# Four transformer layers on one core: the first mixture of experts routed inside the attention before it

### What does the change do?

- The routing of mixture 0 moves into attention 0. A new class `Places` holds its tensors and steps. For batch b the steps hang on quads counted from 7 + 4b: statistics on DVE at its end and the reciprocal root on POOL (STATS, quad +0), normalising on ACT (+1), transposes into the free columns of the score banks, their copies by DVE inside `score`, logits on PE, and the pick of 6 by DVE (+2), choice, running counts and places (+3), gates (+4). Then come 12 scatters, 3 in each of the quads +5 to +8; each of the 3 waits for its own mark of progress in the quad (scores, values, transposes). A scatter writes 128 rows of 336 floats (token, gates, number of the token) straight to the row of expert and place in DRAM. Within the attention batches 0 to 5 are routed; of the scatters those of batches 0 to 4 and 4 of batch 5 are sent, and batch 6 is measured and normalised. The remaining 8 + 12 + 12 scatters and the routing of batches 6 and 7 stand at the start of the mixture's stage.
- Gone are the norm stage of the mixture, its table in DRAM, the routing of all tokens at once, and the sort by matmuls.
- The loop's gathers on POOL become plain loads on SP, one per expert, up to 8 ahead. An expert's region of DRAM has 2048 rows, of which the first 128 are read, and are blanked beforehand by SP during the attention (one more write of 64 x 128 rows of 1344 bytes). The number of the row to add to is read from the loaded row itself. POOL keeps only the adds, with the same waits.
- The shared expert moves out of the loop to before it, between the routing steps of batches 6 and 7.
- The loads of the experts' weights start with the mixture's block instead of its norm stage; router, tables and shared weights are loaded with the attention's weights.

```diff
+class Places:
+    FIRST, PER_BATCH, EARLY = 7, 4, 6
+    STATS, NORMED, TURNED, CHOSEN, RANKED, GATED, SENT = 0, 1, 2, 2, 3, 4, 5
...
+    def batch_at(self, q, step):
+        b, rest = divmod(q - step - self.FIRST, self.PER_BATCH)
+        last = self.EARLY if step <= self.NORMED else self.EARLY - 1
+        return b if rest == 0 and 0 <= b <= last else None
...
+    def send(self, pool, b, n):
+        t, k = b * QT + n // self.cfg.top, n % self.cfg.top
+        self.nc.gpsimd.indirect_dma_start(self.scratch.rows, bass.IndirectOffsetOnAxis(self.slot[:, t, k:k + 1], 0),
+                                          self.rows[:, t, :], None).then_inc(self.sent, 16)
+    def pool_end(self, pool, q, progress):
+        each = QT * self.cfg.top // self.PER_BATCH
+        for part in range(self.PER_BATCH):
+            b = self.batch_at(q, self.SENT + part)
...
+            for n in range(each):
+                pool.wait_ge(*progress[n])
+                self.send(pool, b, part * each + n)
...
@@ narrow_attention_stage: tensor, score and transposed
+                    if dispatch:
+                        dispatch.tensor_turn(pe, q - 1, [s_bank[g][:, P:2 * P] for g in range(4)])
...
+                        if dispatch and g == 3:
+                            dispatch.tensor_strip(pe, q, t_bank[1][:, NB:NB + P])
@@ vector
+                        if dispatch:
+                            dispatch.vector_turned(dve, q - 1, g, s_bank[g][:, P:2 * P])
...
+                    if dispatch:
+                        dispatch.vector_middle(dve, q)
...
+                        dispatch.vector_end(dve, q)
@@ gpsimd
+                    dispatch.pool_end(pool, q, ((scores_done, 4 * min(q + 2, QUADS)), (value_done, q), (t_done, 4 * (q + 1))))
@@ fixed_experts_stage: sync
+                sp.wait_ge(places.sent, 16 * TILES * TOP)
+                for e in range(E):
+                    if e >= RING:
+                        sp.wait_ge(added[(e - RING) % SUMS], landed(e - RING))
+                    sp.dma_start(tile_rows[e % RING][:], scratch.rows[e * ROOM:e * ROOM + P, :]).then_inc(row_loaded[e % RING], 16)
@@ gpsimd
-                        nc.gpsimd.indirect_dma_start(tile_rows[n % RING], None, scratch.table, bass.IndirectOffsetOnAxis(gather_ids[:, n:n + 1], 0))\
...
+                places.rstd(pool, B - 1)
+                for b in range(places.EARLY - 1, B):
+                    pool.wait_ge(places.row_ready, b + 1)
+                    for n in range(places.in_front if b == places.EARLY - 1 else 0, QT * TOP):
+                        places.send(pool, b, n)
+                for e in range(E):
+                    pool.wait_ge(product_ready, e + 1)
+                    need(pool, added[e % SUMS], landed(e) - 16)
```

More of the change, by code:

```diff
@@ L1380, in keys @@
                         nc.gpsimd.tensor_tensor(tiles, tiles, out_bias[:].to_broadcast([P, QT, C]), ALU.add).then_inc(bias_added, 1)
-                for b in range(B):
-                    keys(b)
+                if not dispatch:
+                    for b in range(B):
+                        keys(b)
+                    return
+                dispatch.pool_setup(pool)
+                keys(0)
+                for q in range(QUADS):
+                    b, n = place_of(q)
+                    if n == 0 and b + 1 < B:
+                        keys(b + 1)
+                    dispatch.pool_end(pool, q, ((scores_done, 4 * min(q + 2, QUADS)), (value_done, q), (t_done, 4 * (q + 1))))
+ROOM = TILES * P
 class FixedExperts:
@@ L1593, in _ @@
+                places.ranks(pe, first, ranks_of(first))
+                places.logits(pe, second, logits_of(second))
+                shared_up(1)
+                shared_down(0)
+                places.ranks(pe, second, ranks_of(second))
+                shared_up(2)
+                shared_down(1)
+                shared_up(3)
+                shared_down(2)
+                shared_down(3)
+                steps_of(transpose_rows, up, transpose_hidden, down)
             @block.scalar
             def _(act):
-                for h in range(HALVES):
-                    act.wait_ge(logits_done, h + 1)
-                    nc.scalar.activation(logits_t[:, h, :], logits_bank[h][:], ACT.Copy).then_inc(logits_copied, 1)
@@ L1624, in scaled @@
                         .then_inc(product_ready, 1)
-                steps_of(None, activate, None, scaled, shared_activate, None)
+                first, second = LAST
+                copy(first)
+                places.normalise(act, second)
+                places.exponentials(act, first)
+                copy(second)
+                places.exponentials(act, second)
+                for c in range(CHUNKS):
+                    shared_activate(c)
+                steps_of(None, activate, None, scaled)
@@ L1673, in _ @@
-                assert now == 0
-                ins.then_inc(chosen_ready, 1)
-                dve.wait_ge(scored_ready, 1)
-                after(nc.vector.tensor_tensor(scored[:], chosen[:], scored[:], ALU.mult))
-                after(nc.vector.tensor_reduce(total[:], scored[:], AX.X, ALU.add))
-                after(nc.vector.reciprocal(inv[:], total[:]))
-                nc.vector.tensor_tensor(rows[:, :, C:C + E], scored[:], spread(inv[:], E), ALU.mult).then_inc(gates_ready, 1)
-                dve.wait_ge(ranks_done, 1)
@@ L1682, in _ @@
-                for h in range(HALVES):
-                    part = slice(h * HT, (h + 1) * HT)
-                    ranks = place_bank[h][:].rearrange("p (t e) -> p t e", t=HT)
-                    nc.vector.tensor_tensor(slots[:, part, :], ranks, base[:].to_broadcast([P, HT, E]), ALU.add)
-                    ins = nc.vector.scalar_tensor_tensor(chosen[:, part, :], ranks, float(P), chosen[:, part, :], ALU.is_lt, ALU.mult)
-                after(ins)
-                after(nc.vector.tensor_tensor(slots, slots, chosen[:], ALU.mult))
```

546 lines of the change are left out of this document (354 added, 192 removed).

### Where does the old version spend its time?

The page is one execution under the profiler, slowest core; times in us unless marked ns, Lnnn a source line. Parts: engine busy times, 40 slices in busy tenths (PEclk is TensorE's granted clock), DMA queues, the critical chain, the costliest instruction groups (busy, mean ns, idle before and its releaser), DMA issues. The chain is left out here.

```text
span 3008.3 us, 64777 instructions
## 1 busy us (share of the span) xinstructions
PE 2607.2 (87%) x19821; PEld 2195.1 (73%) x19821; DVE 1955.4 (65%) x6103; ACT 1547.4 (51%) x4636; POOL 915.0 (30%) x820
## 2 busy tenths in 40 slices
PE   6984986699996699999967589999999989799996
PEld 5762554566664599999955489999999988467774
DVE  5667323688785688878863567777777788445554
ACT  5885221699995555555562344444554444223332
POOL 2110786201101422222226511111111144536664
PEclk8996755799998799999989799999999999899998
DMA  6003455899401111110114433233323234756777
GB/s 195 2 2 126 90 93 126 291 362 340 170 2 46 63 36 54 36 53 28 36 75 143 177 98 100 86 104 103 102 84 102 82 125 139 320 113 115 116 116 158
DMA packets 241445, 346.39 MB, mean 115 GB/s; under 512 B 30593, under 2 KB 208313, under 8 KB 238113
## 3 DMA queue, kind: packets, MB, share of 16 engines
q1 hardware_dynamic: 202208, 282.08, 29.0%
q0 software_dynamic: 38976, 61.11, 11.0%
HBM read 108.56 MB, written 150.64 MB: 86 GB/s over the span
## 5 line engine op out<-in xcount | busy, mean ns | idle before, releaser
L666 PE MATMUL bank<-norm_t_high,w 128*128 128x256 f32 (+1 forms) x2176 | 446.7, 287 | 8.3 <-DVE w L865 8.3
L830 ACT ACTIVATE probs<-bank,neg_max 128x256 f32<-128x256 f32 (+1 forms) x512 | 224.4, 443 | 407.9 <-DVE inv L946 398.6
L666 PEld LDWEIGHTS bank<-norm_t_high,w 128*128 128x128 f32 x2176 | 363.6, 194 | 9.0 <-issue 9.0
L1269 ACT ACTIVATE probs<-neg_scores,bound 128x256 f32<-128x256 f32 (+1 forms) x768 | 367.0, 486 | 3.8 <-DVE bound L1340 3.2
L666 PE MATMUL bank<-norm_t_low,w 128*128 128x256 f32 (+1 forms) x1088 | 310.2, 285 | 0.0
L1340 DVE CUSTOM_DVE_ANT_0 neg_scores<-bank,table 128x256 f32<-128x256 f32 (+1 forms) x768 | 261.7, 397 | 64.1 <-PE bank L1181 64.1
L981 POOL TENSOR_TENSOR summed<-turned 128x512 f32<-128x512 f32 x64 | 82.5, 1288 | 614.7 <-DVE turned L897 604.9
L726 PE MATMUL bank<-k,q 128*128 128x256 f32 (+1 forms) x1536 | 245.4, 296 | 0.0
L3017 POOL DMA_INDIRECT sums<-norm_ffn x127 | 197.3, 1553 | 156.7 <-ACT norm_ffn L2914 142.1
L952 DVE SCALAR_TENSOR_TENSOR x_sb<-bank,inv,x_sb 128x256 f32<-128x256 f32 (+1 forms) x512 | 224.3, 480 | 29.8 <-DVE inv L946 19.5
L838 ACT ACTIVATE probs_t<-bank 128x384 fp32r<-128x384 f32 (+1 forms) x256 | 139.5, 545 | 199.7 <-PE bank L736 199.5
(11 more groups left out here) (439 smaller groups left out, 6037.7 us busy)
## 6 DMA issues: line engine op xcount, KB each, us to landing
rows<-blank SPq DMA_DIRECT2D x1, 77976.0 KB, 241.1
z<-norm_t_high SPq DMA_DIRECT2D x96, 256.0 KB, 2.5
z<-norm_t_low SPq DMA_DIRECT2D x96, 256.0 KB, 2.5
norm_ffn<-rows SPq DMA_DIRECT2D x127, 152.0 KB, 2.6
weights<-in_experts SPq DMA_DIRECT2D x1, 17024.0 KB, 49.3
q_turned<-halves SPq DMA_DIRECT2D x256, 64.0 KB, 2.0
k_turned<-halves SPq DMA_DIRECT2D x256, 64.0 KB, 2.0
rows<-in_attention SPq DMA_DIRECT2D x7, 1280.0 KB, 6.4
```

Source lines behind the costliest of these rows:

```text
L666: ins = nc.tensor.matmul(out, stationary(a), moving(c), start=(kt == 0 and m == 0), stop=(kt == n - 1 and m == 2))
L830: ins = nc.scalar.activation(probs[j % 2][:, t, 0:width], s_bank[j % 2][:, score_columns(causal, t)], ACT.Exp, bias=neg_max[j % 2][:, t:t ...
L1269: ins = nc.scalar.activation(probs[q % 2][g][:, t, 0:width], neg_scores[g][:, t, 0:width], ACT.Exp, bias=bound[q % 2][:, g, t:t + 1], scal ...
```

### How fast was the old version?

| what | us |
| --- | --- |
| median of 3 runs | 3001.62 |
| the profiled execution, its own time | 3010.14 |
| its span (first to last instruction) | 3008.3 |
| attention 0, without its norm stage | 24.5 to 230.8 |
| mixture 0: norm and routing | 230.8 to 303.8 |
| mixture 0: loop over experts | 303.8 to 511.0 |
| mixture 0: sums and statistics | 511.0 to 533.9 |

### What happened to the run time?

Change in run time: -0.68%.

The changed kernel took 2980.51 us in the median of 5 runs, the kernel before 3001.62 (5 runs); the ratio is 0.9932, with a 95% interval of 0.9917 to 0.9946. So the change gains 21 us; 17.3 were forecast, and the time was to be 2984. One run of the five, 3114.84, was disturbed and is left out of the ratio.

A forecast was written before the change was run, and what follows sets the result against it. POOL's issuing was taken to bound the expert loop, with PE and ACT nearly full in attention 0. Loop 24.6 gained, routing 23.4 gained, attention 30.7 lost: 17.3 us off 3001.6, so 2984; range of all 2948 to 3004.

The forecast's parts named there:

- The bound before: Loop over experts: POOL's issuing bounds at 3.18 us per expert; after the change PE at 2.73, 24.6 us gained.
- The tail: End of the expert loop, after its 63 steps: 13.1 us before, 10.6 taken for the changed kernel.
- The clock: Expert loop: PE's clock taken as 0.50 throughout, 24.6 us gained; at 1.00 it would be 53.6.
- the row of 0.50 at 87% busy: Loop before the change, after the wide products: PE's clock stayed at 0.50 though PE was busy 43.7 of 50 us.
- rival 1: Expert loop mostly at clock 1.00, adds bounding at 2.27 us per expert: 29 us more gained, 2955; chance 0.25.
- The routing: From the attention's end to the loop's first transpose: POOL's chain with 32 scatters ends last; 23.4 us gained.
- The attention: Attention 0: added routing steps come partly onto its path, 30.7 us lost; bounds 14.6 and 57.2.
- 9.2 x 0.52 = 4.8 us per batch: Attention 0: PE's 2.1 and DVE's 7.1 us added, 52% on the path as in attention 3; 28.7 for six batches.
- rival 2: Attention 0: added steps come onto the path in full, 57.2 us lost in place of 30.7, 3010; chance 0.10.
- Rival 3: Attention 0: scatters hold up DVE beyond 0.22 us each, 20 us more at a third of 0.96, 3004; chance 0.06.
- Rival 4: Routing before the loop: weights and scatters pile up, the loop begins 13 us later, 2997; chance 0.12.
- Rival 5: Attention 0 hides nearly all of the added work, 14.6 us lost, 2968; chance 0.12.

The follow-up runs named there:

- Runs 2 to 5: The changed kernel plus unused products per expert: one of 512 columns, 2982.31 us; two, 3034.16; one of 256, 3062.60; width varied within the loop, 3016.31.
- run 12: The changed kernel plus one unused product per expert, 512 columns wide for the first three experts and 384 after: 2973.32 us, ratio to before 0.9909.
- run 11: The changed kernel without the last 12 scatters, those of batch 7, behind the attention: 2978.11 us.
- Runs 7 to 9: The changed kernel, six attention batches without three DVE steps, 2980.51 us; routed batches with eight more DVE copies, 2994.73; with PE's transposes and logits twice, 3000.72.
- run 9: The changed kernel with PE's transposes and logits made twice in each routed batch of the attention: 3000.72 us.
- run 6: The changed kernel with the loop's tile loads issued by POOL, as plain loads, in place of SP: 2991.41 us.
- run 10: The changed kernel with the attention's last four scatters moved to the next stage, ahead of its 32: 2989.18 us.

### Why was the prediction right?

**The bound before.** POOL's issuing bounded the loop: once it issues less, PE is next at 2.73 us, the row from which it was taken. 63 steps were to take 172.0 us and took 168.1 (471.68 - 303.60): the first four together take 7.2 us (to the transpose at 310.81), the others 2.73 each. The tail was 12.0 for 10.6. Right for the reason given.

**The clock.** The one choice that mattered, 0.50 or 1.00 (29 us apart), went by the row of 0.50 at 87% busy, and fell right. Runs 2 to 5 and 12 show what lies behind it: the loop's own products leave the clock at 0.50 even with PE always busy, and wide ones beside them lift it. So rival 1 was true in its condition (a kernel with it runs) and false for this kernel. Its number, 2.27 us per expert from the adds, was not reached: in run 12 pairs of adds start 4.7 to 5.2 us apart, released by a landing, where the forecast took 4.54. As PE has 2.43 us per expert there too, how fast the adds could go alone is not shown.

**The routing.** From the stage's start to the first transpose 280.4 - 230.8 = 49.6 us were forecast, and it took 48.5. Here 32 scatters at 1.27 us from 258.04 to 299.6, the landing and a load make it, and run 11 shows that it is the scatters.

**The attention.** This is the term that was mis-sized: 24.3 us for 30.7, of which 20.2 lie in the quads (the last sum into x at 249.42 for 229.21) and 4.1 at the boundary, where I had 2 for a longer last quad and nothing for POOL. In the eight profiles with the same attention code it is 20.6 to 27.6, always under 30.7. The step was "9.2 x 0.52 = 4.8 us per batch". Against an undisturbed batch it was 4.0. DVE got 6.1 and PE 1.56, so 7.7 and not 9.2, and 52% of that is 4.0: that the share taken from attention 3 fell right to the digit is luck. Runs 7 to 9 show that it is no share of a sum: PE's time comes in full, DVE's nearly in full in one place and to a quarter in another. If PE's 1.56 came in full like those of run 9, DVE's 6.1 brought the other 2.4; that split is worked out, not measured. The prediction also called DVE's room like attention 3's, though its own rows have DVE busy 60% of the time here and 75% there. The rest, 0.9 per batch, is a gain that I had not seen: before, three of five batches had a fall of the clock of 1.55 us, after none of four. Part of it is the draw of one profile: in four of the eight just named one of those four batches had such a fall.

**The rivals.** Of rival 2 the half was true (PE's time in full), and DVE's slack made the difference. Rival 3 is out: DVE was busy 0.19 us more at most in a batch with 12 scatters. Rival 4 is out: the loop began 48 us after the stage did. Rival 5 had 14.6 for the attention, too little.

**The sum.** By the terms the trace gained 27.3 us where 17.3 were forecast, each term erring to the same side (6.4, 1.1 and 2.5). That the median came out 3.5 us from the forecast is partly luck: some 6 of these 10 us don't appear in the medians, and no run says where they went. (The stretches that the change touches, 24.5 to 533.9, are a sixth of the span and not the twelfth of the prediction's first lines; no term used it.)

### What carries over to other kernels?

Where an engine's queue is relieved, take the next bound from a row in which no engine waits, and read it at the clock of that row: the choice of the clock was worth more here than any count of instructions. Work put into the slack of a full schedule has a price by engine and by place: add or take away a microsecond on each engine and read one period at an undisturbed clock, instead of carrying one share over. Where PE runs at half the clock without a pause, a wide product thrown in can pay for itself, but its width has to be tried: here 256 columns cost 82 us in the median, and 384 gained 12 in the loop and 7 in the median, the last not clear of noise.

### What did the runs show that was not expected?

- Products that nobody needs made the loop faster: 2.73 us per expert without, at clock 0.50; 2.43 with one of 384 columns, at 1.00; 3.97 with one of 256, at 0.50. PE is busy 50.00 of 50 us in all three. Why the clock is granted in one and not in the others these runs don't tell.
- The end of a stage waits for POOL's scatters: with the last issued at 247.97 the next stage began at 255.1, 6.2 us after the scatter's own row ended; with the last at 244.33, at 254.3, right behind DVE. What POOL does in that time no row shows.
- The stages behind, the same code in all kernels, took from 2469.7 us (the changed kernel) to 2481.4 (run 6) from the landmark to the end of the span, 2472.4 and 2474.4 in the two profiles of before, and 2475.7 to 2479.0 in the other ten. The mean of those ten is 2477.0, 3.6 us above before's two. That is most of the 5.1 us between the 26.2 of the landmark and the 21.1 of the medians, but the comparison is weak: the two profiled executions of before (3010.14 and 3008.12 us) lay 8.5 and 6.5 above the median of 3001.62, and no run traces the difference to a stage; in attention 0 a fall of the clock came to a batch or not although the batch's code was the same (none in four batches of the changed kernel, one of 1.6 us in run 10). That such falls make up the rest is argued, not shown.
